# Attention 1 of a fused early-fusion layer: three sets of instructions change places in their engines' orders

## The chip, the cores and the metric

One Trainium2 chip, 8 cores. Every core runs the same program on 8 of the 64 sequences; no core waits for another. The time is that of one execution on the device, in microseconds, of the slowest core, as the median of the runs.

## The reference, cut to what matters

```python
h = tok(x)                                   # 16 image tokens of 256 features, from patches
h = concatenate([h, txt], axis=1)            # 16 + 128 = 144 tokens, 64 sequences
h = h + attn(layernorm(h))                   # attention 1: 16 heads of 16, + its own residual
h = h + ffn(layernorm(h))                    # attention 2 (16 heads of 64, causal, latent keys), then 9 experts

def attn(x, qkv_w, qkv_b, fc_w, fc_b):       # attention 1
    qkv = (einsum('bnd,ed->bne', x, qkv_w) + qkv_b).reshape(b, n, 16, 48)
    q, k, v = split(qkv, 3, axis=-1)
    attn = softmax(einsum('bhqd,bhkd->bhqk', q, k) * 16 ** -0.5, axis=-1)
    out = einsum('bhqk,bhkd->bhqd', attn, v).transpose(0, 2, 1, 3).reshape(b, n, d)
    return einsum('bnd,ed->bne', out, fc_w) + fc_b + x
```

## The kernel before, in words

The layer runs as four stages in one program: the embedding, attention 1, attention 2 and the experts. The code is a list of instructions for each engine, in the order in which the engine takes them; between engines there are semaphores only. So the order inside a pass is written out by hand, and an instruction that waits holds all that stand behind it on its engine.

Attention 1 keeps features on the partitions and the 144 tokens on the free axis. Its loop makes a pass for each of a core's 8 sequences, and a pass s works on several sequences at once: it weighs and finishes sequence s, makes the scores and their maxima for n = s + 1, loads the stacked queries and keys of u = s + 2, projects queries and keys of m = s + 3, and starts the layer norm of k = s + 4. The last passes begin attention 2 in place of what attention 1 no longer needs (`B.` in the code).

Tokens are taken as a main part of 128 and a remainder of 16, which lies in the unused places of a 128-row tile, so most products come in a main form and a `_rem` form. The 16 heads go in 4 groups of 4 (g = 0 to 3), a group in two PSUM banks. Scores are computed twice: as they are, to find the maxima (`scores`, lines 368 and 377; `maxima` on VectorE, lines 495 and 497), and transposed, with the maxima as extra rows of the stack, for the exponentials (`scores_t`, line 410; `scores_t_rem`, line 420; `exps` on ScalarE, lines 592 and 593). Queries and keys are split into three bf16 parts for this, and the parts go to DRAM and come back stacked along the partitions (`stack` on SyncE, lines 277 and 282).

The steps that the change and the prediction speak of:

- TensorE: `project_qk` (line 330, which 0 for queries and 1 for keys; for m of 3 and more it waits for the exponentials of group 2, whose banks it takes), `project_v_rem` and `project_v` (lines 339, 346; they wait for `nt`, that is for `max_rows`), `weigh` (lines 433, 436), `fc` (line 450, the output product; it waits for a_ot and for the centring of k, since both use one bank), `turn_max` (lines 389, 390), `var` (line 318).
- ScalarE: `qk_out` (line 564, PSUM to SBUF with bias), `first_part` (line 572), `second_part` (line 578), `inv_sums` (lines 598, 600: logarithm, then exponential), `out_even` (lines 525, 526), `max_rows` (line 585), `inv_std` (lines 555, 557).
- VectorE: `out_odd` (lines 533, 534), `sums` (line 541), `spread_max` (line 519), `maxima`, `centre` (line 458; in attention 2 line 1025), `v_out` (lines 472, 478), `split_max` (lines 506 to 512), `residual` (line 548).
- GpSimd: `third_part` (line 639), `divide` (line 645, writes a_ot), `square`, `add_squares`, `add_norm` (line 627), `normalise` (line 465), `add_tiles` (line 609; line 1214 in attention 2), `rest_one` (line 633), `copy_keys_rem` (line 489, the keys of the remainder tokens, copied into the tile that `scores_t_rem` loads).
- SyncE, for each sequence: two writes of the first part once the casts are done, a write of the second part, a read, a write of the third part, and five reads, each behind the writes that it needs.

Three of the waits, as they stand in the code:

```python
# scores_t, g of 2 and 3
        elif s < seqs - 1:
            pe.wait_ge(sem["max"], GROUPS * (s + 1) + g)
# fc
        pe.wait_ge(sem["ot"], s + 1)
        need(pe, sem["h1"], s)
        if s < seqs - 1:
            pe.wait_ge(stats, n_stats)
# copy_keys_rem
        stack_done(pool, s)
        need(pool, sem["st"], GROUPS * s)
```

Of the kernel before, what the change touches and what calls it, by code (L numbers as in the profile page):

```python
# [1838 lines left out]
def build(nc, dram, out, seqs):  # L1839
# [11 lines left out]
    with ExitStack() as ctx:  # L1851
# [23 lines left out]
        with nc.Block() as block:  # L1875
# [32 lines left out]
            def _(pe):  # L1908
# [36 lines left out]
                for s in range(seqs):  # L1945
                    n, m, k, b, p = s + 1, s + 3, s + 4, s + 4 - seqs, s % 2
                    if n == last:
                        pe.wait_ge(b_sem["raw"], 1)
                    elif s == last:
                        pe.wait_ge(b_sem["qnl"], 1)  # L1950
                    A.scores_t(pe, s, 0)
                    if n < seqs:
                        A.scores(pe, n, 0)
                    A.scores_t_rem(pe, s, 0)
                    if n < seqs:
                        A.scores_rem(pe, n, 0)
                        A.project_v_rem(pe, n)
                        A.project_v(pe, n)
                    else:
                        B.project_v(pe, 0)  # L1960
                    if k < seqs:
                        A.mean(pe, k)
                    elif b < 2:
                        B.mean(pe, b)
                    A.scores_t(pe, s, 1)
                    if n < seqs:
                        A.scores(pe, n, 1)
                    A.scores_t_rem(pe, s, 1)
                    if n < seqs:
                        A.scores_rem(pe, n, 1)  # L1970
                    if s > 0 and k < seqs:
                        A.fc(pe, s - 1, a_sem["xc"], k + 1)
                    elif s > 0:
                        A.fc(pe, s - 1, b_sem["xc"] if b < 2 else b_sem["nb"], min(b + 1, 2))
                    if s == last:
                        pe.wait_ge(b_sem["vout"], 1)
                    A.weigh(pe, s, p, 0)
                    A.scores_t(pe, s, 2)
                    if n < seqs:
                        A.scores(pe, n, 2)  # L1980
                    A.scores_t_rem(pe, s, 2)
                    if n < seqs:
                        A.scores_rem(pe, n, 2)
                    if k < seqs:
                        A.var(pe, k)
                    elif b < 2:
                        B.var(pe, b)
                    if n < seqs:
                        A.turn_max(pe, n, 0)
                    if m < seqs:  # L1990
                        A.project_qk(pe, m, 0)
                    elif m == seqs:
                        pe.wait_ge(b_sem["weights"], B.WEIGHTS)
                        pe.wait_ge(b_sem["tables"], B.TABLES)
                        pe.wait_ge(b_sem["const"], B.CONST)
                        B.project_rope(pe, 0)
                    elif n == last:
                        B.project_nope(pe, 0)
                    A.scores_t(pe, s, 3)
                    if n < seqs:  # L2000
                        A.scores(pe, n, 3)
                    A.scores_t_rem(pe, s, 3)
                    if n < seqs:
                        A.scores_rem(pe, n, 3)
                    if m < seqs:
                        A.project_qk(pe, m, 1)
                    A.weigh(pe, s, p, 1)
                    if n < seqs:
                        A.turn_max(pe, n, 1)
# [211 lines left out]
            def _(act):  # L2221
# [16 lines left out]
                for s in range(seqs):  # L2238
                    n, u, m, k, b = s + 1, s + 2, s + 3, s + 4, s + 4 - seqs
                    A.exps(act, s, 0)  # L2240
                    if s > 0 and u < seqs:
                        A.second_part(act, u, 1)
                    if s > 0:
                        A.inv_sums(act, s - 1)
                    if 0 <= b < 2:
                        B.square(act, b)
                    A.exps(act, s, 1)
# [7 lines left out]
                        A.max_rows(act, n, 0)  # L2255
                    if 0 <= b < 2:
                        B.inv_mean_square(act, b)
                    if m < seqs:
                        A.qk_out(act, m, 0)
                    A.exps(act, s, 3)  # L2260
                    if m < seqs:
                        A.first_part(act, m, 0)
                        A.qk_out(act, m, 1)
                        A.first_part(act, m, 1)
# [80 lines left out]
            def _(pool):  # L2345
# [29 lines left out]
                for s in range(seqs):  # L2375
                    n, u, m, k, b, p = s + 1, s + 2, s + 3, s + 4, s + 4 - seqs, s % 2
                    if s > 0 and u < seqs:
                        A.third_part(pool, u, 0)
                        A.third_part(pool, u, 1)
                    if s > 0:  # L2380
                        A.divide(pool, s - 1)
                    if k < seqs:
                        A.square(pool, k)
                        A.add_squares(pool, k)
# [15 lines left out]
                        A.add_tiles(pool, k + 1)  # L2400
                    elif b + 1 < 2:
                        B.add_tiles(pool, b + 1)
                    if b == 0:
                        B.layer_norm(pool, 0, 0)
                    if m < seqs:
                        A.rest_one(pool, m, 0)
                        A.rest_one(pool, m, 1)
                    if n < seqs:
                        A.copy_keys_rem(pool, n)
                for s in range(seqs):  # L2410
                    n, m, p = s + 1, s + 2, s % 2
                    if m < seqs:
# [64 lines left out]
```

## Time and profile before

| what | us |
|---|---|
| runs, median (lowest to highest of 3) | 413.7 (413.4 to 415.37) |
| the profiled execution | 413.58 |
| its span, slowest core (core 0) | 411.7 |
| spans of the 8 cores | 407.4 to 411.7 |
| mean granted TensorE clock of the cores | 0.958 to 0.975 |
| busy, core 0: TensorE matmul / weight load | 359.1 / 309.3 |
| busy, core 0: VectorE / ScalarE / GpSimd | 241.6 / 230.8 / 163.5 |

The span runs from the first to the last instruction of a core; the 1.9 us between it and the execution's own time lie around it. All times below are of core 0, from its first instruction. The loop of attention 1 runs from 48 us to about 154 us. In the lines of a timeline the engine is PE (TensorE), PEld (its weight loads), ACT (ScalarE), DVE (VectorE), POOL (GpSimd) or SPq (SyncE's queue); "x8" is eight instructions merged into a line, and what stands in brackets is how long the engine was idle before it, and who ended that.

### The profile page before, as it was taken

What the parts mean: (1) busy time and instruction counts of PE and PEld (TensorE: products, weight loads), DVE (VectorE), ACT (ScalarE), POOL (GpSimd) and SP (SyncE); (2) the same over time, 40 slices, a digit from 0 to 9 for tenths busy, and PEclk for the clock granted to TensorE, in tenths of its full rate; (3) what the DMA queues carried; (4) which work ended last, traced back from release to release, by engine and by line L of the source; (5) the groups of instructions that cost most, each with busy time, mean ns of one, the idle gap of its engine ahead of it and who ended that gap; (6) DMA issues with size and microseconds to landing.
All of it is one profiled execution on the core that took longest, in us unless ns stands there. A gap on an engine that the chain in (4) does not pass through costs nothing.

```text
span 411.7 us, 9953 instructions; the slowest of 8 cores (407.4 to 411.7 us)
## 1 busy us (share of the span) xinstructions
PE 359.1 (87%) x3776; PEld 309.3 (75%) x3776; DVE 241.6 (59%) x663; ACT 230.8 (56%) x529; POOL 163.5 (40%) x193
## 2 busy tenths in 40 slices
PE   5485588889888778999999999989799989999996
PEld 4374366767667567787777878777679989998996
DVE  5153778888986927384847566654552543544433
ACT  1053256786675647577777878685655353343331
POOL 2244435565352434151636151424303732433331
PEclk9998689999999979999999999999999999999999
DMA  7968975445560040444252433314000000100101
GB/s 185 261 155 158 168 194 132 119 99 117 118 135 11 20 98 24 93 116 129 80 147 61 138 75 82 87 32 102 14 2 2 2 1 2 38 2 0 40 0 38
DMA packets 22526, 33.73 MB, mean 82 GB/s; under 512 B 5916, under 2 KB 14012, under 8 KB 22480
## 3 DMA queue, kind: packets, MB, share of 16 engines
q1 hardware_dynamic: 20896, 31.84, 31.2%
q0 software_dynamic: 864, 0.85, 1.6%
q8 instruction: 30, 0.49, 0.5%
q10 hardware_dynamic: 720, 0.41, 0.5%
q14 instruction: 16, 0.13, 0.1%
HBM read 18.54 MB, written 5.90 MB: 59 GB/s over the span
## 4 chain that ended last, share of the span: by engine, by line
PE 42%; issue 20%; DVE 16%; POOL 10%; ACT 8%; DMA 2%; ACTq 0%; POOLq 0%; DVEq 0%
PE psum L1448 10%; PE psum L1474 5%; PE psum L1006 4%; DVE b_nmax L1079 2%; DMA e_pos<-in_pos 2%; PE psum L330 2%; PE psum L947 2%; DVE b_swapped L1057 2%; PE psum L953 2%; PE psum L948 2%; PE psum L949 2%; PE psum L450 1%; DVE m_up L1492 1%; DVE b_roped L1069 1%; POOL a_rest L633 1%
## 5 line engine op out<-in xcount | busy, mean ns | idle before, releaser
L1448 PE MATMUL psum<-m_xn,m_up 128*128 128x384 f32 x324 | 61.6, 339 | 0.0
L1448 PEld LDWEIGHTS psum<-m_xn,m_up 128*128 128x128 f32 x324 | 56.3, 188 | 0.9 <-issue 0.6
L1645 POOL TENSOR_TENSOR m_hidden<-m_hidden,m_hidden 128x384 fp32r<-128x384 f32 x26 | 26.9, 1033 | 56.2 <-ACT m_hidden L1624 56.2
L1624 ACT ACTIVATE m_hidden<-m_hidden 128x384 fp32r<-128x384 f32 x26 | 13.7, 526 | 47.0 <-DVE m_hidden L1560 41.1
L1230 POOL TENSOR_TENSOR b_with_cos<-b_raw,b_rope_cos 128x720 f32<-128x720 f32 x8 | 13.7, 1714 | 61.4 <-ACT b_raw L1156 61.4
L1557 DVE TENSOR_TENSOR m_gated<-psum,m_silu 128x384 f32<-128x384 f32 x23 | 12.8, 558 | 40.3 <-PE psum L1448 25.9
L1474 PE MATMUL psum<-m_hidden,m_down 128*128 128x384 f32 x156 | 31.2, 337 | 0.0
L592 ACT ACTIVATE a_prob<-psum 128x576 f32<-128x576 f32 x32 | 20.8, 650 | 14.7 <-PE psum L420 14.2
L1474 PEld LDWEIGHTS psum<-m_hidden,m_down 128*128 128x128 f32 x156 | 27.5, 188 | 0.0
L330 PE MATMUL psum<-a_xn,a_wqk 128*128 128x144 f32 x128 | 22.4, 331 | 5.4 <-DVE a_xn L465 3.1
L495 DVE TENSOR_REDUCE a_nmax<-psum 128x4 f32<-128x576 f32 x32 | 24.1, 754 | 4.4 <-PE psum L377 3.7
L1190 ACT ACTIVATE b_prob<-psum 128x512 f32<-128x512 f32 x32 | 19.0, 593 | 13.3 <-PE psum L953 13.2
L1247 POOL TENSOR_TENSOR b_ot<-b_ouz,b_rz 128x576 f32<-128x576 f32 x8 | 14.7, 1842 | 26.7 <-ACT b_rz L1208 26.7
L330 PEld LDWEIGHTS psum<-a_xn,a_wqk 128*128 128x128 f32 x128 | 19.6, 221 | 7.0 <-issue 4.6
L1079 DVE TENSOR_REDUCE b_nmax<-psum 128x4 f32<-128x512 f32 x32 | 21.1, 677 | 3.6 <-PE psum L913 3.6
L1174 ACT ACTIVATE b_stack_b<-b_stacks 128x512 bf16<-128x512 f32 x32 | 18.3, 625 | 3.7 <-DMA b_stacks<-b_roped_lo 3.7
L633 POOL TENSOR_TENSOR a_rest<-a_qk,a_part 128x288 f32<-128x288 f32 x16 | 11.8, 739 | 21.1 <-ACT a_part L572 21.1
L867 PE MATMUL psum<-b_xr,b_wq_nope 128*128 128x144 f32 x128 | 17.7, 292 | 2.5 <-ACT b_raw L1156 1.7
L867 PEld LDWEIGHTS psum<-b_xr,b_wq_nope 128*128 128x128 f32 x128 | 16.1, 190 | 3.6 <-ACT b_raw L1156 2.6
L1617 ACT ACTIVATE m_silu<-psum 128x384 f32<-128x384 f32 x27 | 13.1, 487 | 9.9 <-PE psum L1448 9.9
L1006 PE MATMUL psum<-b_ot,b_wo 128*128 128x144 f32 x128 | 17.7, 292 | 1.1 <-POOL b_ot L1247 1.1
L948 PE MATMUL psum<-b_stacks,b_roped_hi 128*128 128x512 f32 x32 | 18.6, 582 | 0.0
(250 smaller groups left out, 1003.9 us busy)
## 6 DMA issues: line engine op xcount, KB each, us to landing
a_stacks<-a_spill SPq DMA_DIRECT2D x48, 144.0 KB, 4.1
a_spill<-a_part SPq DMA_DIRECT2D x32, 144.0 KB, 2.8
b_stacks<-b_nope SPq DMA_DIRECT2D x64, 72.0 KB, 2.0
b_stacks<-b_roped_hi SPq DMA_DIRECT2D x32, 72.0 KB, 2.0
b_stacks<-b_roped_lo SPq DMA_DIRECT2D x32, 72.0 KB, 2.0
m_raw_up<-in_up SPq DMA_DIRECT2D x4, 512.0 KB, 4.1
m_raw_down<-in_down SPq DMA_DIRECT2D x4, 256.0 KB, 4.3
h<-in_txt SPq DMA_DIRECT2D x2, 448.0 KB, 8.1
```

The costliest lines, as they stand in the source:

```text
L330: mm = pe.matmul(ps[:, qk_bank(n, which), t * T:(t + 1) * T], wqk[:, k, 2 * which + t, :], xn[n % STAGES][:, k, :], start=(k == 0), stop=( ...
L495: dve.tensor_reduce(nmax[:, 0, HPG * g:HPG * g + HPG].rearrange("p (b j) -> p b j", b=2), two_heads(b).rearrange("p b (j k) -> p b j k", j ...
L592: act.activation(prob[g % 2][:].rearrange("p (b j) q -> p b (j q)", b=2), two_heads(b), ACT.Exp, scale=HD1 ** -0.5)
L867: mm = pe.matmul(ps[:, first_bank(n) + g // 2, (g % 2) * T:(g % 2 + 1) * T], wq_nope[:, k, g, :], xr[:, k, :], start=(k == 0), stop=(k == ...
L948: pe.matmul(b, roped_hi[p][:, GROUPS, 0:P], q, start=False, stop=False)
L1006: mm = pe.matmul(ps[:, 6, t * T:(t + 1) * T], wo[:, G, t * P:(t + 1) * P], ot[:, G, :], start=(G == 0), stop=(G == GROUPS - 1))
L1079: dve.tensor_reduce(nmax[:, HPG * G:HPG * G + HPG], ps[:, G % 2, :].rearrange("p (m k) -> p m k", m=HPG), AX.X, ALU.max, negate=True).then ...
L1174: act.activation(stack_b[:, own, :], places(p)[:, own, 0:P].bitcast(F32), ACT.Copy).then_inc(sem["cast"], 1)
L1190: act.activation(prob_of(s, G)[:], ps[:, 4 + G % 2, :].rearrange("p (m q) -> p m q", m=HPG), ACT.Exp, scale=0.125).then_inc(sem["exp"], 1)
L1448: mm = pe.matmul(gu[b][w][:, 0:width], up_parts[a][:, i, k, w, :], xn_parts[p][x][:, k, :], start=(j == 0 and k == 0), stop=(j == 2 and k ...
L1474: mm = pe.matmul(y[t][:, 0:width], down_parts[a][:, i, t * P:(t + 1) * P], hidden_parts[b][x][:], start=(i == 0 and j == 0), stop=(i == AL ...
L1645: pool.tensor_tensor(hidden_parts[b][1][:], hidden[b][:], hidden_parts[b][0][:].bitcast(F32), ALU.subtract).then_inc(sem["lo"], 1)
```

## The change

On TensorE the query projection of sequence m is issued behind the fourth group's scores, directly ahead of the key projection. On ScalarE the exponentials of group 3 are issued ahead of the copy of the projected queries, and the inverse sums ahead of the second part's cast. On GpSimd the division is issued between the two halves of the third part, and the copy of the remainder keys behind the tile sum, ahead of the two rest subtractions. No instruction is added or removed, and none has other operands or waits.

```diff
@@ TensorE, pass s
                     if n < seqs:
                         A.turn_max(pe, n, 0)
-                    if m < seqs:
-                        A.project_qk(pe, m, 0)
-                    elif m == seqs:
+                    if m == seqs:
                         pe.wait_ge(b_sem["weights"], B.WEIGHTS)
...
                     if n < seqs:
                         A.scores_rem(pe, n, 3)
                     if m < seqs:
+                        A.project_qk(pe, m, 0)
                         A.project_qk(pe, m, 1)
                     A.weigh(pe, s, p, 1)
@@ ScalarE, pass s
                     A.exps(act, s, 0)
+                    if s > 0:
+                        A.inv_sums(act, s - 1)
                     if s > 0 and u < seqs:
                         A.second_part(act, u, 1)
-                    if s > 0:
-                        A.inv_sums(act, s - 1)
                     if 0 <= b < 2:
                         B.square(act, b)
...
                     if 0 <= b < 2:
                         B.inv_mean_square(act, b)
+                    A.exps(act, s, 3)
                     if m < seqs:
                         A.qk_out(act, m, 0)
-                    A.exps(act, s, 3)
-                    if m < seqs:
                         A.first_part(act, m, 0)
                         A.qk_out(act, m, 1)
                         A.first_part(act, m, 1)
@@ GpSimd, pass s
                     if s > 0 and u < seqs:
                         A.third_part(pool, u, 0)
-                        A.third_part(pool, u, 1)
                     if s > 0:
                         A.divide(pool, s - 1)
+                    if s > 0 and u < seqs:
+                        A.third_part(pool, u, 1)
...
                     elif b + 1 < 2:
                         B.add_tiles(pool, b + 1)
+                    if n < seqs:
+                        A.copy_keys_rem(pool, n)
                     if b == 0:
                         B.layer_norm(pool, 0, 0)
                     if m < seqs:
                         A.rest_one(pool, m, 0)
                         A.rest_one(pool, m, 1)
-                    if n < seqs:
-                        A.copy_keys_rem(pool, n)
```

## Rows read from the trace of the kernel before

**Rows 1.** The page: span, busy time of TensorE, its granted clock in 40 slices

```profile
span 411.7 us, 9953 instructions; the slowest of 8 cores (407.4 to 411.7 us)
PE 359.1 (87%) x3776; PEld 309.3 (75%) x3776; DVE 241.6 (59%) x663; ACT 230.8 (56%) x529; POOL 163.5 (40%) x193
...
PEclk9998689999999979999999999999999999999999
```

**Rows 2.** Timeline of TensorE, passes 3 and 5; start us, us, engine, line, operation

```profile
89.04 0.25 PE L420 MATMUL psum<-a_stacks,a_keys_rem 128*32 128x144 bf16 x4 [0.52 <-POOL a_keys_rem L489]
...
92.23 1.25 PE L450 MATMUL psum<-a_ot,a_fcw 128*128 128x144 f32 x8 [0.57 <-POOL a_ot L645]
...
96.40 1.22 PE L330 MATMUL psum<-a_xn,a_wqk 128*128 128x144 f32 x8 [0.46 <-ACT a_probrem L593]
97.46 0.41 PE L410 MATMUL psum<-a_stacks 128*128 128x144 bf16 x4
...
98.05 0.25 PE L420 MATMUL psum<-a_stacks,a_keys_rem 128*32 128x144 bf16 x4
...
98.30 1.25 PE L330 MATMUL psum<-a_xn,a_wqk 128*128 128x144 f32 x8
...
118.73 1.25 PE L450 MATMUL psum<-a_ot,a_fcw 128*128 128x144 f32 x8 [0.57 <-POOL a_ot L645]
```

**Rows 3.** Timeline of ScalarE, pass 3

```profile
89.33 0.65 ACT L592 ACTIVATE a_prob<-psum 128x576 f32<-128x576 f32 x1 [0.32 <-PE psum L420]
...
90.05 0.45 ACT L578 ACTIVATE a_part<-a_rest 128x288 bf16<-128x288 f32 x1
90.38 0.44 ACT L598 ACTIVATE a_z<-a_z 128x288 f32<-128x288 f32 x1
90.86 0.44 ACT L600 ACTIVATE a_rz<-a_z 128x288 f32<-128x288 f32 x1
...
99.07 0.45 ACT L572 ACTIVATE a_part<-a_qk 128x288 bf16<-128x288 f32 x1
99.58 0.65 ACT L564 ACTIVATE a_qk<-psum,a_bqk 128x144 f32<-128x144 f32 x2
...
100.61 0.36 ACT L525 ACTIVATE a_ou<-psum,a_half 128x144 f32<-128x144 f32 x1
...
101.60 0.28 ACT L585 ACTIVATE a_nt<-psum 32x144 bf16<-32x144 f32 x1
```

**Rows 4.** Timeline of VectorE, pass 3

```profile
88.41 0.37 DVE L533 SCALAR_TENSOR_TENSOR a_den<-psum,a_half,a_den 128x144 f32<-128x144 f32 x1 [0.72 <-ACT a_den L526]
...
91.10 0.46 DVE L458 TENSOR_TENSOR a_xc<-h,psum 128x288 f32<-128x288 f32 x1
...
96.67 0.29 DVE L497 TENSOR_REDUCE a_nmax_rem<-psum 128x1 f32<-128x144 f32 x1
...
101.28 0.37 DVE L533 SCALAR_TENSOR_TENSOR a_den<-psum,a_half,a_den 128x144 f32<-128x144 f32 x1 [0.72 <-ACT a_den L526]
```

**Rows 5.** Timeline of GpSimd, pass 3

```profile
91.38 0.79 POOL L645 TENSOR_TENSOR a_ot<-a_ou,a_rz 128x288 f32<-128x288 f32 x1
...
97.71 0.56 POOL L1214 TENSOR_TENSOR b_xs<-h 128x144 f32<-128x144 f32 x1
```

**Rows 6.** Timeline of ScalarE, end of pass 4 and pass 5

```profile
115.26 0.28 ACT L585 ACTIVATE a_nt<-psum 32x144 bf16<-32x144 f32 x1
...
118.45 0.63 ACT L592 ACTIVATE a_prob<-psum 128x576 f32<-128x576 f32 x1
```

**Rows 7.** Timeline of SyncE, its DMA issues in passes 1 and 3

```profile
67.33 3.15 SPq L282 DMA_DIRECT2D a_stacks<-a_spill  x5
...
91.36 1.58 SPq L277 DMA_DIRECT2D a_spill<-a_part  x1
```

**Rows 8.** Timeline of TensorE's weight loads, start of pass 4

```profile
101.25 0.24 PEld L368 LDWEIGHTS psum<-a_stacks 96*128 96x128 bf16 x4 [0.30 <-DMA a_stacks<-a_spill]
```

**Rows 9.** The page: DMA issues, KB each, median us from issue to landing

```profile
a_stacks<-a_spill SPq DMA_DIRECT2D x48, 144.0 KB, 4.1
```

## The prediction

> **What bounds the kernel now.** I read the page first [rows 1]. TensorE is busy for 359.1 us of 411.7, but that is a mean over four stages, so it does not say what these eight lines are worth. The diff touches the loop of attention 1, and there only passes 0 to 5 of eight. The timeline of TensorE shows that passes 1 to 4 repeat: the output product of line 450 starts at 66.49, 79.36, 92.23 and 105.10, 12.87 us apart each time, and the other seven cores show the same distance. One pass is therefore enough to read. I take the pass s = 3 and call its start of line 450 x (x = 92.23, next x = 105.10).
>
> In that pass TensorE waits three times [rows 2]: 0.52 us for the copied remainder keys, 0.57 us for the divided output a_ot, and 0.46 us for exponentials of the third group, together 1.55 us. These are the three waits that the three parts of the diff aim at. The question is what is late next, so I traced the ring of dependences that goes once around the pass: line 450, the second query projection (98.30, x + 6.07), its copy on ScalarE at 99.58, the even half of the output at 100.61 [rows 3], the odd half on VectorE at 101.28, then VectorE's serial work up to the centring [rows 4]. The centring matters because line 450 waits for it too (`fc` waits for xc, the same PSUM bank). From the odd half to the end of the centring VectorE needs 91.10 + 0.46 - 88.41 = 3.15 us. So the centring would allow the next x at 101.28 + 3.15 + 0.05 = 104.48. It comes at 105.10 because a_ot is later: that chain closes the ring today, with 0.62 us of slack on the other.
>
> **The change part by part, in the pass s = 3.**
> Projection behind the fourth scores. TensorE no longer waits for the exponentials (0.46), but it goes to the transposed scores of group 3, and these wait for the maxima of the next sequence's third group, as both use banks 2 and 3. The maxima end at 96.67 + 0.29 = 96.96 [rows 4]. TensorE is free at 95.94 (96.40 less its 0.46), so it now stands for 1.06 us, where the trace shows 0.46. No row shows this wait; its release to the first matmul I take as 0.04 us, with 0 and 0.14 as bounds (0.14 is what lies between the exponentials and 96.40). The scores then start at 97.00 instead of 97.46; they need 98.30 - 97.46 = 0.84; the two projections follow at 97.84 and, 1.06 later, at 98.90. The second one was at 98.30, so it is 0.60 late.
> ScalarE. Exponentials of group 3 come first and end before the first projection does (97.84 + 1.22 = 99.06). The query copy goes from 99.10 to 99.75, its cast follows at 99.78, and the key copy starts 0.51 after the cast (99.07 to 99.58) at 100.29, against 99.58. The even output is 1.03 behind it (99.58 to 100.61), at 101.32 instead of 100.61: 0.71 late. VectorE's odd half follows at 101.99, the centring ends at 105.14, and line 450 may start at 105.19. This ring has become 12.96 us long: 0.09 more than today.
> Keys copied behind the tile sum. Four transposed remainder matmuls now end at about 97.84, GpSimd is free at 97.71 + 0.56 = 98.27 (tile sum, [rows 5]), and the 0.39 us copy is done by 98.7, far ahead of the next pass. The 0.52 us wait goes, and GpSimd's rest subtractions are not held up, because their casts come later than that. What is late next is ScalarE: its max rows now end at 101.60 + 0.28 + 0.71 = 102.59, the exponentials of group 0 start at 102.63, and the remainder value projection waits for the same rows.
> Inverse sums ahead of the second part. From the exponentials to the end of the reciprocal it takes 90.86 + 0.44 - 89.33 = 1.97 us; the cast between them accounts for 90.38 - 90.05 = 0.33, which goes: 1.64. So the reciprocal is ready at 104.27, GpSimd divides from 104.33 to 105.12 (0.79, and no third part ahead of it), and line 450 may start at 105.18 [rows 5]. This chain gained what it was meant to, and meets the other within 0.01 us.
> So the sum of one pass is +0.09 us (the bounds of the new wait make it +0.05 to +0.19), although 1.55 us of waits are gone. For the four distances from pass 0 to pass 4: +0.36.
> Pass 4 has the first square of attention 2 on ScalarE between centring and exponentials; with the centring later, line 433 waits about 0.10.
> Pass 5 gains. The tail of pass 4 on ScalarE runs without a gap in either order, so its max rows still end at 115.26 + 0.28 = 115.54 [rows 6]. Today the exponentials then wait for the keys copy, which stands behind the rest subtractions. Now they go at 115.56, the reciprocal is ready at 117.20, the division at 118.07, and line 450 starts at 118.13 instead of 118.73 [rows 2]. But the exponentials of group 1 stay at 118.45, as the centring and the square ahead of them do not move; they end at 119.26 and hold line 433 at 119.30 instead of 119.81. So -0.51.
> The transfers. The third part of the stack now stands behind the division, and the second behind the inverse sums: relative to x the third part is done at x + 0.64 instead of x - 0.93, 1.57 later, the second 1.16 later. SyncE's six reads stand behind them. The reads take 4.1 us in the median to land, up to 4.8 in pass 1, where SyncE's last five issues end at 70.48 (the last issued at 70.1) and the last lands at 74.9, x + 8.4 [rows 7, 9]; in passes 2 and 4 that is x + 7.0 and 6.9. The next scores can take it up to x + 9.7 before they delay the exponentials of group 0 (102.63, x + 10.4, less some 0.7 for the scores and the remainder matmuls ahead of them), so there it is hidden. In pass 3 SyncE needs 1.58 us for one issue, and the scores of the next pass wait for the transfer already, until 101.2, x + 9.0 [rows 7, 8]. There the delay shows: 1.16 to 1.57, less 0.7 of slack, some 0.4 to 0.8. I take 0.6; 0 is the lower bound (if that long issue does not come back), 0.8 the upper.
> Sum: 0.36 + 0.10 - 0.51 + 0.6 = +0.55 us. The profiled execution took 413.58 us (span 411.7), the median of the runs is 413.7, 0.1 above; I add 0.5 to the median: 414.2. Nothing behind pass 5 is touched; it carries the shift only. What a measurement here can tell from no change is about 0.5%, 2.1 us.
>
> **The rivals.**
> A. The three waits go and nothing takes their place: 1.55 us in passes 0 to 4 each, 7.75 us, 405.8 us. For it: TensorE is the busiest engine and these are its only gaps. Against it: the maxima end 0.5 us before the old start of those scores and no more, and the ring over ScalarE and VectorE had 0.62 of slack. This is also what the Trainium skill's page "Perfetto Trace Analysis", section "Optimization Strategy", would lead one to: take the most contended engine, find its gaps, and let the dependences behind them finish sooner. 0.08.
> B. TensorE's wait for the maxima is shorter than I think, and only VectorE's own idle time can be won: 0.72 us in front of the odd half [rows 4], five passes, 3.6 us: 410.1. 0.09.
> C. Slower: the reads of the stack. Place: the scores of the next pass behind SyncE's last read. It decides from a landing later than x + 9.7. If in all of passes 1 to 4 the transfers take as long as in pass 3, each loses 0.8: 3.2 us, 416.9. For it: with this order the reads are issued 1.2 to 1.6 us later everywhere, and pass 1 had only 1.3 to spare. Against it: three of the four landed by x + 8.4. 0.12.
> D. The 1.06 us gap lets TensorE's granted clock fall. The page's clock line [rows 1] stays at 9 in slices 6 to 11 (62 to 123 us), with gaps of up to 0.57 us, and shows a 7 in slice 14 (144 to 154 us), behind this loop's last passes, where TensorE waits more. A slice is 10.3 us, so a 7 is some 5 to 6 us at 1.2 instead of 2.4 GHz, which costs about 3 us of TensorE's work: 416.6. The Trainium skill's page "TensorE: Matmul & The Clock Gate", section "What's actually happening", says that the clock is granted by how busy the engine has been of late; as the idle time of a pass stays near 1.6 us in all, the sum goes without it. 0.05.
>
> **How the numbers follow.** The forecast, a shift below 2.1 us either way, has 0.66; faster by more has A and B, 0.17; slower by more C and D, 0.17. The range takes in B and C and leaves out A: 410.0 to 417.0. The forecast's own range is 413.2 to 415.0, from the bounds above.
>
> **What would show it.** Right: line 450 of the next profile still every 12.9 to 13.0 us in passes 1 to 4; the waits for the keys copy and the exponentials gone; a new wait of about 1 us on TensorE at line 410, released by VectorE's line 497; line 450 released by the centring or a_ot with nearly no wait; the even output 9.1 us behind x instead of 8.4; line 510's 0.68 us cast at the pass's end short, and worth nothing. Wrong: a distance of 12.4 or less, or line 368 waiting for transfers by a microsecond in several passes.

## The result, and the profile after

The changed kernel takes 416.02 us (median of 20 runs), the kernel before 414.34 (20 runs on the same chip): ratio 1.0047, interval 1.0031 to 1.0062. The ratio is taken over the fast runs alone (in a slower state of the chip some runs of either kernel took 425 to 448 us), so it isn't that of the two medians: it stands for 1.95 us or 0.47% slower. The interval does not hold 1, so the change is a small loss; it is just inside the 0.5% that count here as no change, and inside the forecast's range. Put on the median that the forecast started from, it is 413.7 + 1.95 = 415.65, beyond the 413.2 to 415.0 that the likeliest case had for itself. The case forecast, no change beyond 0.5%, came; its sum was +0.55.

The profiled execution of after took 417.01 us, its span is 415.2. From the page:

```profile
span 415.2 us, 9953 instructions; the slowest of 8 cores (408.7 to 415.2 us)
...
PE 360.6 (87%) x3776; PEld 311.0 (75%) x3776; DVE 237.7 (57%) x663; ACT 231.4 (56%) x529; POOL 163.8 (39%) x193
...
PEclk9778699898999989999999999999999999999999
```

Beside [rows 1], TensorE is busy for 1.5 us more with the same 3776 instructions, and the clock line has an 8 in slices 7 and 9, counted from 0 as in the prediction (73 to 83 us and 93 to 104 us), where before had 9s. (Slices 1 to 3, 14 and 15 differ too, ahead of and behind the passes in which the order changed.) So read first how far apart the starts of line 450 are, in all eight cores:

| distance, us | before | after, cores 0, 3 to 7 | after, cores 1 and 2 |
|---|---|---|---|
| pass 1 to 2, 2 to 3, 3 to 4, 4 to 5 | 12.87, 12.87, 12.87, 13.63 | 13.21, 13.21, 13.21, 13.21 | 14.85, 13.21, 14.74, 13.21 |
| pass 1 to 5 | 52.25 | 52.86 | 56.02 |
| pass 5 to 7 | 27.42 | 27.61 | 27.61 |
| pass 7 to attention 2's first output product (line 1006), median | 36.70 (35.85 to 36.84) | 36.72 (36.70 to 37.17) | 35.74 |

Two different things are in this table. A regular pass has become 0.34 us longer in every core, and in two cores two passes are 1.5 to 1.6 us longer still. A regular pass first: the timeline of TensorE, core 1, pass 2 (x = 81.57, next x = 94.78), with two rows of pass 1 ahead of it.

```profile
71.90 0.41 PE L410 MATMUL psum<-a_stacks 128*128 128x144 bf16 x4 [1.23 <-DVE a_nmax_rem L497]
...
72.73 3.90 PE L330 MATMUL psum<-a_xn,a_wqk 128*128 128x144 f32 x16
...
84.97 0.48 PE L318 MATMUL psum<-a_sqs,ones_avg 128*128 128x144 f32 x2 [0.20 <-DVE h L548]
...
86.74 0.41 PE L410 MATMUL psum<-a_stacks 128*128 128x144 bf16 x4 [1.23 <-DVE a_nmax_rem L497]
...
87.58 2.23 PE L330 MATMUL psum<-a_xn,a_wqk 128*128 128x144 f32 x16
...
92.24 0.44 PE L339 MATMUL psum<-a_wv,a_xn 128*16 128x64 f32 x16 [0.39 <-ACT a_nt L585]
...
94.78 1.24 PE L450 MATMUL psum<-a_ot,a_fcw 128*128 128x144 f32 x8
```

The waits of [rows 2] for the keys copy, for a_ot and for the exponentials are gone. In their place stand 1.23 us at line 410, released by VectorE's line 497, 0.39 us for the max rows at line 339, and 0.20 us at line 318 for VectorE's residual (line 548): 1.82 us in all, against 1.55 before. VectorE's timeline of the same pass shows why the first one is so long.

```profile
80.97 0.45 DVE L458 TENSOR_TENSOR a_xc<-h,psum 128x288 f32<-128x288 f32 x1
...
84.19 0.64 DVE L548 SCALAR_TENSOR_TENSOR h<-psum,a_fcb,a_res 128x144 f32<-128x144 f32 x2
84.74 0.36 DVE L533 SCALAR_TENSOR_TENSOR a_den<-psum,a_half,a_den 128x144 f32<-128x144 f32 x1
...
86.31 0.29 DVE L497 TENSOR_REDUCE a_nmax_rem<-psum 128x1 f32<-128x144 f32 x1
...
91.58 0.37 DVE L533 SCALAR_TENSOR_TENSOR a_den<-psum,a_half,a_den 128x144 f32<-128x144 f32 x1 [2.17 <-ACT a_den L526]
...
94.18 0.46 DVE L458 TENSOR_TENSOR a_xc<-h,psum 128x288 f32<-128x288 f32 x1
```

From the centring (line 458) to the maxima of the third group (line 497) no wait is shown: it is one list of work. ScalarE, same pass:

```profile
88.86 0.65 ACT L564 ACTIVATE a_qk<-psum,a_bqk 128x144 f32<-128x144 f32 x2 [0.40 <-PE psum L330]
...
89.89 0.64 ACT L564 ACTIVATE a_qk<-psum,a_bqk 128x144 f32<-128x144 f32 x2
90.56 0.44 ACT L572 ACTIVATE a_part<-a_qk 128x288 bf16<-128x288 f32 x1
90.91 0.36 ACT L525 ACTIVATE a_ou<-psum,a_half 128x144 f32<-128x144 f32 x1
```

Now the ring can be added up, from the end of one centring to the end of the next: list on VectorE to the end of the maxima 81.42 to 86.60, 5.18; release 0.14 (the scores at 86.74); scores, both projections and ScalarE's copies and casts up to the even output at 90.91, 4.17; the odd half at 91.58, 0.67; VectorE's list to the end of the centring at 94.64, 3.06. Together 13.22, and the distance is 13.21. The ring doesn't go through line 450 or a_ot, which only follow: line 450 starts 0.14 us behind the centring's end and 0.06 behind the division's (94.72). The GpSimd row for the division, which answers to [rows 5]:

```profile
93.92 0.80 POOL L645 TENSOR_TENSOR a_ot<-a_ou,a_rz 128x288 f32<-128x288 f32 x1 [1.24 <-ACT a_rz L600]
```

Before, the same list ran from the centring's end at 91.56 to 96.96 [rows 4], 5.40 us, and the centring had ended 0.67 us ahead of line 450. Now it ends 0.14 ahead. So relative to x the maxima end later, x + 5.03 instead of x + 4.73, although the list itself is 0.22 us shorter.

The second thing is the clock. The stretches of 13 us over core 1 (the column behind the engines' busy times is the granted clock):

```profile
core 1: us, PE busy (x) PEld busy (x) DVE busy (x) ACT busy (x) POOL busy (x), PEclk, DMA share, GB/s
66.00:79.00 13.00, 11.20 (x133) 9.21 (x130) 8.76 (x31) 7.50 (x23) 6.67 (x11) 0.87 0.50 101
79.00:92.00 13.00, 11.34 (x156) 9.13 (x156) 10.30 (x38) 9.02 (x26) 7.08 (x12) 1.00 0.52 111
92.00:105.00 13.00, 11.29 (x123) 9.40 (x124) 10.08 (x36) 7.64 (x22) 6.09 (x10) 0.87 0.54 112
```

In the first and third stretch part of the time runs at 1.2 instead of 2.4 GHz. The row at 72.73 shows it: the same 16 matmuls take 3.90 us for 2.23, 0.8 us behind the end of a gap of 1.23 us. The gap at 86.74 is as long, and the clock held there.

### The profile page after: what moved, and what is told of

It reads as the page before. It is cut to its first block, busy times and chain, and to the rows that moved or that the text cites. A ratio compares the mean times of both kernels' runs of the same rounds, so it can differ in the third digit from the quotient of the medians.

```text
span 415.2 us, 9953 instructions; the slowest of 8 cores (408.7 to 415.2 us)
## 1 busy us (share of the span) xinstructions
PE 360.6 (87%) x3776; PEld 311.0 (75%) x3776; DVE 237.7 (57%) x663; ACT 231.4 (56%) x529; POOL 163.8 (39%) x193
## 4 chain that ended last, share of the span: by engine, by line
PE 43%; DVE 19%; issue 12%; ACT 11%; SPq 7%; POOL 4%; DMA 3%; DVEq 0%; ACTq 0%; POOLq 0%
PE psum L1448 10%; PE psum L1474 5%; SPq L804 5%; PE psum L330 4%; DVE a_nmax L495 3%; PE psum L1006 3%; DMA h<-in_txt 2%; PE psum L947 1%; DVE b_nmax L1079 1%; PE psum L953 1%; PE psum L948 1%; PE psum L949 1%; PE psum L884 1%; ACT b_stack_b L1174 1%; SPq L250 1%
## 5 line engine op out<-in xcount | busy, mean ns | idle before, releaser
L330 PE MATMUL psum<-a_xn,a_wqk 128*128 128x144 f32 x128 | 24.1, 359 | 3.1 <-DVE a_xn L465 3.1
L1190 ACT ACTIVATE b_prob<-psum 128x512 f32<-128x512 f32 x32 | 19.0, 594 | 13.2 <-PE psum L953 13.2
L330 PEld LDWEIGHTS psum<-a_xn,a_wqk 128*128 128x128 f32 x128 | 22.4, 251 | 4.2 <-issue 1.9
L564 ACT ACTIVATE a_qk<-psum,a_bqk 128x144 f32<-128x144 f32 x32 | 10.4, 375 | 16.9 <-PE psum L330 16.9
L410 PE MATMUL psum<-a_stacks 128*128 128x144 bf16 x128 | 13.9, 234 | 6.6 <-DVE a_nmax_rem L497 6.1
L1617 ACT ACTIVATE m_silu<-psum 128x384 f32<-128x384 f32 x27 | 13.2, 488 | 9.9 <-PE psum L1448 9.8
```

The lines of the kernel that those rows point to most:

```text
L330: mm = pe.matmul(ps[:, qk_bank(n, which), t * T:(t + 1) * T], wqk[:, k, 2 * which + t, :], xn[n % STAGES][:, k, :], start=(k == 0), stop=( ...
L1190: act.activation(prob_of(s, G)[:], ps[:, 4 + G % 2, :].rearrange("p (m q) -> p m q", m=HPG), ACT.Exp, scale=0.125).then_inc(sem["exp"], 1)
```

## The experiments

In each kernel everything that isn't in its diff is as in the kernel named. Distances are from starts of line 450 in eight cores; "x1 to x5" are the four distances from pass 1 to pass 5 (before: 52.25, after: 52.86).

**One part each.** e3 is the kernel before with the copy of the remainder keys moved, and nothing else:

```diff
 # GpSimd, pass s, on the kernel before
+                    if n < seqs:
+                        A.copy_keys_rem(pool, n)
                     if b == 0:
                         B.layer_norm(pool, 0, 0)
...
-                    if n < seqs:
-                        A.copy_keys_rem(pool, n)
```

> The kernel before with only the keys copied behind the tile sum. Theory: the exponentials of group 0 then start behind the max rows, 0.28 us earlier than behind the copy: line 450 every 12.55 to 12.65 us, 1.2 to 1.8 us faster in all, ratio 0.996 to 0.997. Rival (the wait for the copy was worth its whole 0.52 us a pass): 12.35, 2.6 us. Rival (the copy is not on the path): 12.87, ratio 1.000.

Measured: 412.06 us, ratio 0.9942 (0.992 to 0.9965); distances 12.58 and 13.08 in pass 4, single passes of 13.08 and 13.50 in two cores. The distances are as expected; the ratio is lower than the 0.996 to 0.997 expected. It stands for 2.4 us, of which x1 to x5 give 1.45; the rest isn't explained.

e4 is the kernel before with only the inverse sums ahead of the second part and the division between the third parts:

```diff
 # ScalarE, on the kernel before
+                    if s > 0:
+                        A.inv_sums(act, s - 1)
                     if s > 0 and u < seqs:
                         A.second_part(act, u, 1)
-                    if s > 0:
-                        A.inv_sums(act, s - 1)
 # GpSimd
-                        A.third_part(pool, u, 1)
                     if s > 0:
                         A.divide(pool, s - 1)
+                    if s > 0 and u < seqs:
+                        A.third_part(pool, u, 1)
```

> The kernel before with only the inverse sums ahead of the second part and the division ahead of the third part's second half. Theory: the chain to a_ot loses the 0.33 us cast, but it still starts behind the keys copy: line 450 every 12.5 to 12.6 us in passes 1 to 4, 1.2 to 1.8 us faster, ratio 0.996 to 0.997, with the later transfers felt in at most one pass. Rival (the later transfers eat the gain): 12.9 and more in several passes, ratio 1.000 or above.

Measured: 413.28 us, ratio 0.9957 (0.9938 to 0.9975); distances 12.54, one pass of 12.62 to 13.04 in some cores, 13.31 in pass 4.

e2 is the kernel before with only the projection behind the fourth scores:

```diff
 # TensorE, on the kernel before
-                    if m < seqs:
-                        A.project_qk(pe, m, 0)
-                    elif m == seqs:
+                    if m == seqs:
...
                     if m < seqs:
+                        A.project_qk(pe, m, 0)
                         A.project_qk(pe, m, 1)
 # ScalarE
-                    if m < seqs:
-                        A.qk_out(act, m, 0)
                     A.exps(act, s, 3)
                     if m < seqs:
+                        A.qk_out(act, m, 0)
                         A.first_part(act, m, 0)
```

> The kernel before with only the projection (and the exponentials of group 3 ahead of its copy) moved. My theory: the ring over the maxima, both projections, the rest subtractions and the keys copy, which is still at the end of GpSimd's pass, gets longer: line 450 every 13.6 to 14.0 us in passes 1 to 4, the wait for line 497 in front of line 410 at 1.0 to 1.3 us, 3.5 to 5 us slower than before, ratio 1.008 to 1.012, and passes with a fallen clock in some cores on top. Rival (the projection's place is harmless, the later transfers cost): distances of 12.4 to 12.9, ratio 0.99 to 1.00.

Measured: 416.11 us, ratio 1.0065 (1.0041 to 1.0089); distances 13.53 and 13.77 in pass 4. Both are somewhat less than expected, and no core's clock fell. TensorE, core 0, pass 2:

```profile
83.98 0.41 PE L410 MATMUL psum<-a_stacks 128*128 128x144 bf16 x4 [1.16 <-DVE a_nmax_rem L497]
...
89.44 0.25 PE L420 MATMUL psum<-a_stacks,a_keys_rem 128*32 128x144 bf16 x4 [0.59 <-POOL a_keys_rem L489]
...
92.63 1.25 PE L450 MATMUL psum<-a_ot,a_fcw 128*128 128x144 f32 x8 [0.57 <-POOL a_ot L645]
```

The new wait is there without the other two parts, and it comes on top of the two old waits. So it is the projection's move, by itself, that brings it and makes a pass 0.66 us longer. The ring that closes here is not the one of the changed kernel, though: VectorE's and GpSimd's rows show it.

```profile
91.51 0.45 DVE L458 TENSOR_TENSOR a_xc<-h,psum 128x288 f32<-128x288 f32 x1
```

```profile
89.00 0.39 POOL L489 COPY a_keys_rem<-a_stacks 96x256 bf16<-96x256 bf16 x1
...
91.79 0.79 POOL L645 TENSOR_TENSOR a_ot<-a_ou,a_rz 128x288 f32<-128x288 f32 x1
```

The centring still ends 0.67 us ahead of line 450, as before. The late projections delay the rest subtractions, these delay the keys copy that stands behind them (its end at 89.39 releases line 420), and the copy delays the division and line 450, as the expectation said.

**Both good parts.** e1 has the diffs of e3 and e4 together and leaves the projection where it was:

> The kernel before with two of the three parts: keys copied behind the tile sum, and inverse sums and division ahead; the query projection stays where it was. My theory (the projection's new place makes TensorE wait for the maxima of line 497 and so lengthens the ring over ScalarE and VectorE, while the other two parts do win): line 450 every 12.2 to 12.4 us in passes 1 to 4 instead of 12.87, no wait for the keys copy, pass 5 0.6 early, in all 2.5 to 3.5 us faster than before, ratio 0.992 to 0.994. Rival (the transfers of the stack, issued 1.2 to 1.6 us later, are what costs): distances of 13 or more, line 368 waiting for transfers, ratio 1.00 or more. Rival (the gains of the two parts are hidden by another chain): 12.8 to 12.9, ratio 1.000.

Measured: 411.55 us, ratio 0.9930 (0.9901 to 0.9958), faster than both kernels. Distances are 12.25: the copy gives 0.29 and the inverse sums 0.33, together 0.62, so they add. Between this kernel and after stands the projection alone: 13.21 less 12.25, 0.96 us a pass. At 12.25 us a pass the stack's transfers are late in one pass of most cores, as here on core 0:

```profile
97.09 0.42 PE L368 MATMUL psum<-a_stacks 96*128 96x144 bf16 x4 [0.83 <-DMA a_stacks<-a_spill]
```

At 13.21 us a pass the profile shows no such wait. The 0.19 us between passes 5 and 7 (27.61 against 27.42) come with these two parts together and with neither alone.

**The maxima brought forward.** If the wait for VectorE's list is what closes the ring, the maxima ahead of the first odd output must shorten it. e6 is the changed kernel with

```diff
 # VectorE, pass s, on the changed kernel
+                    if n < seqs:
+                        A.maxima(dve, n, 2)
                     A.out_odd(dve, s, 0)
                     A.sums(dve, s, 0)
-                    if n < seqs:
-                        A.maxima(dve, n, 2)
```

> The changed kernel with VectorE's maxima of group 2 issued ahead of the first odd output and its sums. Theory (the ring runs from the maxima over both projections to the even output): the transposed scores of group 3 start 0.8 us earlier behind line 450, the next scores then wait for the odd output and start about 0.5 earlier, and line 450 comes every 12.65 to 12.8 us instead of 13.21; 2 to 2.7 us faster than the changed kernel, ratio to the kernel before 0.997 to 1.000. Rival (TensorE's wait for the maxima is idle time that costs nothing and the ring closes elsewhere, over ScalarE or GpSimd): 13.2, ratio 1.004 to 1.005.

Measured: 415.73 us, ratio 1.0021 (1.0001 to 1.0041). Distances 12.72 in passes 1 to 3, and the wait is short (core 0, pass 3):

```profile
95.27 0.41 PE L410 MATMUL psum<-a_stacks 128*128 128x144 bf16 x4 [0.42 <-DVE a_nmax_rem L497]
```

So the ring closes over these maxima, as stated. But pass 4 took 14.52 us in seven cores and gave it back, and the ratio missed the 0.997 to 1.000 that was expected. There VectorE also normalises for attention 2, as its timeline shows (core 0):

```profile
112.24 0.75 DVE L510 CAST a_nmax_parts<-a_nmax 128x16 bf16<-128x16 f32 x1
...
113.46 1.56 DVE L1041 SCALAR_TENSOR_TENSOR b_xr<-b_xc,b_w_ln,b_both 128x144 f32<-128x144 f32 x2
114.94 0.36 DVE L533 SCALAR_TENSOR_TENSOR a_den<-psum,a_half,a_den 128x144 f32<-128x144 f32 x1
...
117.53 0.46 DVE L1025 TENSOR_TENSOR b_xc<-h,psum 128x288 f32<-128x288 f32 x1
```

ScalarE has the even half's sums by 113.71 (its row starts at 113.34 and takes 0.37), but the odd half waits for this list until 114.94, and the centring that line 450 needs comes behind it. e9 keeps the old order from pass 4 on:

```diff
 # VectorE, pass s, on the changed kernel
+                    if b < 0:
+                        A.maxima(dve, n, 2)
                     A.out_odd(dve, s, 0)
                     A.sums(dve, s, 0)
-                    if n < seqs:
+                    if b >= 0 and n < seqs:
                         A.maxima(dve, n, 2)
```

> The changed kernel with VectorE's third-group maxima of the next sequence ahead of the first odd output and sums in passes 0 to 3, and in the old order from pass 4 on, where VectorE also normalises for attention 2. My theory (the new wait for the maxima is what lengthened the ring, and the 14.52 us of pass 4 in the run with the maxima first everywhere comes of VectorE's longer list there): distances of line 450 12.72, 12.72, 12.72, and 13.2 in pass 4 instead of 14.52; time 0.994 to 0.997 of the kernel before. Rival (the maxima first cost as much in pass 4 whatever the order there, for example by way of the transfers): still above 14 in pass 4, and a ratio near 1.00.

Measured: 413.08 us, ratio 0.9979 (0.9958 to 1.0001). Distances 12.71, 12.71, 12.71 and 13.22 in six cores, as the theory has it; the ratio is 0.001 above what was expected, and two cores had 14.85 in pass 4 (below). With the maxima repaired the projection's move still costs 12.71 less 12.25, 0.46 us a pass.

e12 is e1 with the same order of maxima on VectorE:

> The kernel before with the copy part and the inverse-sums part, the projection left where it was, and VectorE's third-group maxima ahead of the first odd output in passes 0 to 3. My theory: without the moved projection TensorE does not wait for these maxima, while the odd half of the output comes 1.0 us later on VectorE, but it does not close the ring by more than 0.2: distances 12.2 to 12.5, ratio 0.992 to 0.996, no better than the same kernel with the old order (0.9930). Rival (the maxima of the third group are late in any order of TensorE): distances below 12.1 and a ratio below 0.990.

Measured: 411.53 us, ratio 0.9934 (0.9911 to 0.9957), with 12.25 in passes 1 to 3 and 12.94 in pass 4. Where the projection stands ahead of the scores, the maxima are not late, and bringing them forward is worth nothing.

**The clock.** Is it the gap that lets it fall? e8 is the changed kernel once more, unchanged:

> The changed kernel itself once more, for the same chip and another profile. Theory: 13.21 us in passes 1 to 4, in one or two cores passes of 14.7 to 14.9 with a granted clock below 1; ratio 1.004 to 1.006. Rival (the passes of 14.8 were an accident of one execution): 13.21 in all eight cores, ratio 1.002 to 1.003.

Measured: 416.15 us, ratio 1.0023 (1.0001 to 1.0044) against the run of before in its own batch. Four cores (3, 4, 5, 7) had two passes of 14.73 to 14.85 each, the other four 13.21 throughout. So the falls return, in other cores and in more of them than expected, while the ratio is below the 1.004 to 1.006 expected.

e5 is the changed kernel with 14 more matmuls in the gap, whose results nothing reads:

```diff
+    def filler(pe, s):
+        pe.wait_ge(sem["exp"], GROUPS * s + 3)
+        for _ in range(14):
+            pe.matmul(ps[:, 0, 0:P], ident[:], ident[:], start=True, stop=True)
...
                         A.turn_max(pe, n, 0)
+                    if m < seqs:
+                        A.filler(pe, s)
```

> The changed kernel with 14 small bf16 products more per pass, in passes 0 to 4, in front of the transposed scores of group 3: they wait for the exponentials of group 2 as the query projection did before, write a part of bank 0 that nobody reads, and fill some 0.8 us of TensorE's 1.23 us gap there. Theory (the gap costs in two ways: the ring of 13.21 us, and a granted clock that falls in a pass of some cores, 14.7 to 14.9 us): distances of 13.2 everywhere, no pass of 14.7, granted clock 1.00 in the whole loop in all eight cores, time 0.5 to 1.5 us below the changed kernel's, ratio to the kernel before 1.001 to 1.004. Rival (the fallen clock has nothing to do with this gap): passes of 14.7 in one to three of the eight cores as before, ratio 1.0047.

The filler fills the gap (core 0, pass 3; the lines behind it are shifted by 6 in this kernel):

```profile
95.21 0.95 PE L396 MATMUL psum<-ident 128*128 128x128 bf16 x14
```

Measured: 417.61 us, ratio 1.0073 (1.0046 to 1.01). Distances 13.21 in passes 1 to 4 of all eight cores, clock 1.00 in them. The total is a miss: it shows no gain but a loss, as three of attention 2's passes took 19.8 to 20.5 us in the median core instead of 19.1 to 19.4. The same kernel once more:

> The changed kernel with 14 more 128x128 bf16 matmuls in the 1.23 us wait, once more, for the granted clock and for attention 2. If the gap is what lets the clock fall: distances 13.21 and clock 1.00 in all eight cores again (the changed kernel without them showed fallen passes in 2 and in 4 cores). If it was luck: passes of 14.7 to 14.9 in some cores. The first passes of attention 2 at 20.3 to 20.5 again if the longer instruction stream is their cause, 19.1 if not.

Measured: 418.11 us (one time). All eight cores at x1 to x5 of 52.83 to 52.91, clock 1.00; attention 2's passes at 20.1, 20.3 and 20.5 in the median again. So both effects repeat. e7 has another filler, 3 fp32 matmuls of 288 columns that were meant to fill some 0.8 us of the gap:

```diff
+    def filler(pe, s):
+        pe.wait_ge(sem["xn"], s + 1)
+        pe.wait_ge(sem["exp"], GROUPS * (s - FIRST) + 3)
+        for _ in range(3):
+            pe.matmul(ps[:, 0, 0:DT * T], wqk[:, 0, 0, :], xn[s % STAGES][:], start=True, stop=True)
...
                         A.turn_max(pe, n, 0)
+                    if m < seqs:
+                        A.filler(pe, m)
```

> The changed kernel with three fp32 products of 288 columns more per pass, in passes 0 to 4, in front of the transposed scores of group 3, into a part of bank 0 that nobody reads. They fill about 0.8 us of the gap with 30 instructions instead of the 140 of the first such kernel, whose passes in attention 2 became longer for another reason. Theory (the gap also lets the granted clock fall): 13.21 in all eight cores, clock 1.00 in the loop, 0.3 to 1 us below the changed kernel on the same chip. Rival: passes of 14.7 in some cores, same time as the changed kernel.

Measured: 422.01 us, ratio 1.0155 (1.0122 to 1.0189): a miss. The filler took 1.69 us and pushed the scores back; x1 to x5 is 55.12 to 55.19 in the eight cores. So its times don't tell what the gap costs; with this filler too no core's clock fell in these passes. e10 is e2 again:

> The projection part alone once more, for the granted clock. It has the 1.16 us wait for the maxima and less busy time on TensorE than the changed kernel (10.67 to 11.2 of 13 us against 11.14). If a gap of this length lets the clock fall by itself, some cores show passes of 0.87 this time; if the fall is bound to the changed kernel's own rhythm, clock 1.00 in all eight cores again, distances 13.53.

Measured: 416.29 us (one time), distances 13.53 except one: core 6 had a pass of 15.18. Its TensorE rows:

```profile
84.44 0.41 PE L410 MATMUL psum<-a_stacks 128*128 128x144 bf16 x4 [1.17 <-DVE a_nmax_rem L497]
85.27 3.90 PE L330 MATMUL psum<-a_xn,a_wqk 128*128 128x144 f32 x16
```

And e9, core 3, pass 4, where the order of after is left and the gap is back:

```profile
104.94 0.41 PE L410 MATMUL psum<-a_stacks 128*128 128x144 bf16 x4 [1.22 <-DVE a_nmax_rem L497]
105.77 3.90 PE L330 MATMUL psum<-a_xn,a_wqk 128*128 128x144 f32 x16
```

All profiles together, passes 1 to 4 (one profile of eight cores for each run), granted clock below 1.00 in stretches of 8 us from 62 to 118 us:

| kernel | longest wait of TensorE at line 410, us | cores whose clock fell |
|---|---|---|
| after; again (e8) | 1.23 | 2 of 8; 4 of 8 |
| projection alone (e2); again (e10) | 1.17 | 0 of 8; 1 of 8 |
| maxima first (e9), pass 4 / passes 1 to 3 | 1.23 / 0.43 | 2 of 8 / none |
| maxima first everywhere (e6) | 0.62 | 0 of 8 |
| with filler (e5, e11, e7) | filled | 0 of 24 |
| before, e1, e3, e4, e12 | none | 0 of 40 |

The nine cores had 15 falls between them, and each began 0.2 to 1.5 us behind the end of a gap of some 1.2 us at line 410. No core without such a gap at that place fell, and filling the gap, in two ways, left none. That this gap is what lets the clock fall, in some of the passes that have it, is shown. Why one core falls and not the next is not. Nor does a gap of that length do it everywhere: e6 had one of 1.23 or 1.24 us ahead of line 450 in pass 5, in seven cores, and e1 and e3 single waits for transfers of 1.08 and 1.05, all with the clock at 1.00 up to 126 us.

## Why the prediction was right or wrong

**The waits that go, and the one that comes: right.** All three waits are gone, the new one is at line 410 and released by line 497, and rival A (every gap won) and rival B (only VectorE's idle time won) are out. The place was right, the size was not: 1.23 us where 1.06 was said.

**The pass's length: mis-sized, and past its upper bound.** The step said +0.09 (bounds +0.05 to +0.19); it is +0.34. Along the step's own terms, each relative to x:
- "The maxima end at 96.67 + 0.29 = 96.96" took them as fixed at x + 4.73. They ended at x + 5.03: +0.30. This is the step that failed. The prediction itself found that the centring and a_ot would now meet. It had then to ask what hangs on the centring: its slack of 0.67 us ahead of line 450 shrinks to 0.14, and VectorE's list behind it starts that much (0.53) later within the pass, of which its shorter length gives back 0.22. The list ran at x + 4.73 only because the centring had ended early.
- The release: 0.04 taken, 0.14 measured, which was the upper bound: +0.10.
- From the scores to the even output 4.17 instead of 4.32: -0.15. The key copy starts 0.34 us after the query's cast does (89.55 to 89.89), not 0.51.
- From the odd half to the centring's end 3.06 instead of 3.15: -0.09; from there to line 450 0.14 instead of 0.05: +0.09.

Sum +0.25 on 12.96: 13.21. The even output stands at x + 9.34 (9.09 said), the odd half at x + 10.01. The single parts bear the first step out: where the centring ends 0.67 us ahead of line 450 (before, e2) the maxima end at x + 4.73 and 4.74, and where it ends 0.15 ahead (e1) at x + 5.03, with the projection in its old place. e6 and e9 show that the ring goes over these maxima: with them ahead in the list it falls to 12.71.

**Copy and inverse sums: right in mechanism.** "This chain gained what it was meant to", and e3, e4 and e1 measure it: 0.29, 0.33, 0.62 a pass. What the prediction didn't do was price each part alone. Its ring shows that the centring had 0.62 us of slack, and that is what e1 won, 12.87 less 12.25.

**Passes 4 and 5: right in direction, too large.** The prediction had line 450 of pass 5 come 0.60 us earlier (118.13 for 118.73), less the 0.10 of pass 4, and 0.09 of it lost again at line 433: -0.41 in all. The distance from pass 4 to 5 fell by 0.42 and passes 5 to 7 took 0.19 more, -0.23 in all.

**The transfers: wrong.** +0.6 was taken and 0 came, the lower bound, but not for the reason that went with it. The profile of after shows no wait for transfers at line 368, so the rival of late reads (C) is out too. SyncE's time for its issues did not shrink. Pass 3 of core 0, the issue of [rows 7] and the five reads behind it, in after:

```profile
91.68 0.32 SPq L277 DMA_DIRECT2D a_spill<-a_part  x1
92.20 4.04 SPq L282 DMA_DIRECT2D a_stacks<-a_spill  x5
```

The five reads before:

```profile
93.85 2.19 SPq L282 DMA_DIRECT2D a_stacks<-a_spill  x5
```

The last issue ended at x + 5.23 (x = 91.01) instead of x + 3.81, and its read landed at x + 9.6 instead of x + 9.0: some 0.65 us later, where 1.16 to 1.57 was priced. What hid it is the pass itself. Behind the two late projections the next scores (line 368) come at x + 9.62 in a regular pass instead of x + 8.74 (in this one at x + 9.68 and 9.03), so they start when the reads have just landed. The delay is real where passes are short: e1 waits 0.83 us.

**The sum.** Clean cores: +0.06 up to x1, +0.61 to x5, +0.19 to x7: +0.86, against +0.55 said (the 0.06 is counted from the first line 433). That the two are close is in part luck: a ring taken 0.25 us a pass too short was for the most part made up by transfers that didn't show. The bounds that the prediction prints also add up to 413.5 to 414.85, not to 413.2 to 415.0. The measured total of +1.95, with a lower bound of 1.28, is more than the clean cores give; rival D bears on the rest.

**Rival D, given 0.05: happened in part.** The clock fell behind the new gap, as D says, in 2 and 4 of 8 cores. D priced about 3 us a fall; a fallen pass costs 1.5 to 1.65, and a core with two of them has lost 56.02 - 52.86 = 3.16 at pass 5. In this profile these two cores then took 35.74 instead of 36.72 up to attention 2's first output product. That this is a return of part of the loss isn't shown, as the same stretch took anything from 35.85 to 36.84 in the cores of before, without a fall in these passes. Since the time is that of the slowest core, some of the loss lands in the median. How much of the remaining 1.1 us it is, execution by execution, isn't known, as only profiled executions show the clock pass by pass; e8, whose profile had falls in four cores, was slower by 0.95 us in the median (0.04 to 1.8), hardly more than the 0.86 of the clean cores.

The argument against D had been that a pass's idle time stays near 1.6 us in all. It rose to 1.82, so that premise was wrong, and it isn't the sum that counts either. Pass 4 of the kernel before has 2.08 us of idle time, in waits of 0.57, 0.46, 0.63 and 0.42, and the clock held in all eight cores; the longest of them:

```profile
113.04 0.76 PE L433 MATMUL psum<-a_probrem,a_vrem 128*128 128x144 f32 x4 [0.63 <-ACT a_probrem L593]
```

In pass 4 of e9 it fell in two cores of eight, with only 1.67 us of idle time in a core that kept its clock, but 1.23 of that in one wait. Together with the place where all 15 falls began, this points to the length of the single wait and not to the sum; no run varies one with the other held. The Trainium skill's page "TensorE: Matmul & The Clock Gate", section "What's actually happening", says that the hardware watches recent activity in a window that runs freely and isn't tied to the kernel. By that rule the same gap may cost one core a pass and the next nothing; that fits the 0 to 4 cores of 8 here, but no run shows where in such a window a gap fell.

## What to carry to other kernels

When a change removes waits in a repeating pass, add up every closed ring of dependences from one engine's event to the same event one pass on, and do it again with the change in place: a list of work whose start had slack ahead of it doesn't keep its place relative to the pass once that slack is used. Price each part of a change by itself as well, as two parts here win 0.7% and the third gives more than that back. And look at the longest single gap on TensorE, not only at the sum: waits of at most 0.64 us left the clock alone here even at 2.08 us a pass, and one of 1.2 us did not always.

## What the runs showed of the hardware

- The granted clock fell behind a gap of 1.16 to 1.23 us in the middle of a loop in which TensorE is busy for 11.2 to 11.4 us of a pass of 13.2 to 13.5. It happened in 9 of 40 profiled cores that had such gaps at line 410 (e9's in one pass only) and in none of 72 without, seven of which had one gap of 1.24 us at another place; a fall made 16 fp32 matmuls take 3.4 to 3.9 us for 2.23 and the pass 1.5 to 1.65 us longer.
- 14 more matmul instructions a pass, in a gap of attention 1, went with passes of attention 2 that were 0.4 to 1.4 us longer in the median core, in both profiles of that kernel, some 80 us and more behind the last filler. VectorE's row for `b_swapped` shows an idle time that no other engine explains: 2.17, 1.44 and 2.06 us in three passes of e5 against 1.49, 0.93 and 1.17 in the same passes of after (core 0). In e7, with 3 larger ones instead of the 14, the first of these passes took 20.1 to 22.1 us in the eight cores instead of 19.0 to 19.5, and the others were as in after, so it doesn't go by the number of instructions alone. The cause stays open.
